# Layer 3 of a four-layer model on 8 cores: expert matmuls over 15 tiles of 128 routed rows in place of all 512 tokens for each of eight experts

## Time and profile before

| | before |
|---|---|
| time, median of three runs | 485.99 us |
| profiled execution, span of its slowest core | 477.4 us |
| PE / VectorE / ScalarE / GpSimd busy | 87% / 67% / 55% / 16% |
| PE's share of the chain that ended last, by the page | 19% |
| up matmuls (L2347) x64 | 31.7 us busy |
| down matmuls (L2358) x224 + x32 | 29.6 + 3.8 us busy |
| granted clock of TensorE, 350 to 365 us and after | 0.50 to 0.61 of full speed, then 1.00 |

### The profile page before, as it was taken

The page is one execution under the profiler, slowest core; times in us unless marked ns, Lnnn a source line. Parts: engine busy times, 40 slices in busy tenths (PEclk is TensorE's granted clock), DMA queues, the critical chain, the costliest instruction groups (busy, mean ns, idle before and its releaser), DMA issues. The chain is left out here.

```text
span 477.4 us, 8553 instructions; the slowest of 8 cores (471.8 to 477.4 us)
## 1 busy us (share of the span) xinstructions
PE 416.6 (87%) x2933; PEld 298.8 (63%) x2958; DVE 321.1 (67%) x806; ACT 263.7 (55%) x663; POOL 75.0 (16%) x146
## 2 busy tenths in 40 slices
PE   3899999999999978998766778888969999999984
PEld 2376657766769647997544656666744567777543
DVE  1579898999884655588594879897344667672117
ACT  3356757766666375666242777888622532225770
POOL 2113343244213102131261000000000000000000
PEclk9999999999999999899899788999977999999999
DMA  5976000000000073000158999999578660000000
GB/s 118 262 177 177 23 22 3 22 24 1 23 23 22 25 198 112 0 1 1 23 158 196 274 242 275 278 280 254 136 225 288 162 89 1 1 1 6 1 0 23
DMA packets 66905, 49.54 MB, mean 104 GB/s; under 512 B 7271, under 2 KB 62619, under 8 KB 66715
## 3 DMA queue, kind: packets, MB, share of 16 engines
q1 hardware_dynamic: 65294, 46.62, 36.8%
q0 software_dynamic: 704, 1.59, 1.5%
q10 hardware_dynamic: 864, 0.79, 0.6%
HBM read 30.81 MB, written 18.09 MB: 102 GB/s over the span
## 5 line engine op out<-in xcount | busy, mean ns | idle before, releaser
L1766 ACT ACTIVATE c_prob<-c_pS,c_low 128x128 f32<-128x128 f32 (+1 forms) x64 | 34.9, 546 | 16.1 <-DVE c_low L1670 16.1
L2277 ACT ACTIVATE d_hid<-d_pX 128x512 f32<-128x512 f32 x32 | 18.9, 599 | 43.8 <-PE d_pX L2347 43.8
L1880 PE MATMUL c_pT<-c_ident,c_prob 128*128 128x128 f32 x160 | 31.3, 297 | 7.9 <-ACT c_probT L1773 4.0
L2347 PE MATMUL d_pX<-d_xnT,wup 128*128 128x512 f32 x64 | 31.7, 608 | 1.0 <-ACT d_hid L2277 1.0
L2358 PE MATMUL d_pX<-d_wdown,d_hid 128*128 128x128 f32 x224 | 29.6, 279 | 0.0
L1026 PE MATMUL a_pG<-a_projected,a_wg 128*128 128x512 f32 x48 | 26.4, 633 | 3.2 <-DVE a_act_in L532 3.1
L2358 PEld LDWEIGHTS d_pX<-d_wdown,d_hid 128*128 128x128 f32 x224 | 27.0, 192 | 1.9 <-issue 1.0
L2296 ACT ACTIVATE d_probT<-d_pX 128x512 f32<-128x512 f32 (+1 forms) x48 | 20.9, 565 | 8.4 <-PE d_pX L2391 5.0
L757 ACT ACTIVATE a_prob<-a_pS,a_low 128x128 f32<-128x128 f32 (+3 forms) x32 | 16.9, 527 | 15.4 <-DVE a_low L544 15.4
L1033 PE MATMUL a_pU<-a_projected,a_wu 128*128 128x512 f32 x48 | 25.1, 604 | 0.1
L2200 DVE TENSOR_REDUCE d_low<-d_pY 128x1 f32<-128x256 f32 (+3 forms) x42 | 19.6, 486 | 7.6 <-PE d_pY L2335 7.5
(11 more groups left out here) (452 smaller groups left out, 1118.9 us busy)
## 6 DMA issues: line engine op xcount, KB each, us to landing
band_dram<-c_prob SPq DMA_DIRECT2D x32, 192.0 KB, 4.3
c_rel<-rel_dram SPq DMA_DIRECT2D x26, 192.0 KB, 4.8
rel_dram<-c_by_place SPq DMA_DIRECT2D x16, 256.0 KB, 4.7
c_band<-band_dram SPq DMA_DIRECT2D x16, 256.0 KB, 4.8
x_all<-x SPq DMA_DIRECT2D x8, 256.0 KB, 5.7
rel_dram<-a_beside SPq DMA_DIRECT2D x8, 256.0 KB, 4.0
ln_rows<-a_ln SPq DMA_DIRECT2D x8, 256.0 KB, 2.3
wup<-L_upT SPq DMA_DIRECT2D x8, 256.0 KB, 6.6
```

The lines of the kernel that those rows point to most:

```text
L1766: act.activation(prob[:, h % 3, at_prob(n):at_prob(n) + k_of(n)], pS[:, n % SB, 0:k_of(n)], ACT.Exp, bias=low[:, n:n + 1], scale=-1.0, acc ...
L1880: last = pe.transpose(pT[:, bank_of["item", n], u * P:(u + 1) * P], prob[:, n // NT % 3, at_prob(n) + u * P:at_prob(n) + (u + 1) * P], ide ...
L2277: act.activation(hid[:, e % 2, c, :], up_bank(n), ACT.Gelu).then_inc(hid_made.sem, 1)
L2347: pe.matmul(up_bank(n), wup[:, e, c * P:(c + 1) * P], xnT[:, :], start=True, stop=True).then_inc(up_ready.sem, 1)
```

```diff
+CHOICES = 2
+
+TILES = (CHOICES * S + E * (P - 1)) // P
...
+                sp.dma_start(kept.by_tile(kept.routed_dram), beside[:, 0:P].unsqueeze(1).to_broadcast([P, TILES, P])).then_inc(cleared, 16)
...
-        weights3 = [(kept.wup[:, e, :], w["L3_upT"][:, e, :]) for e in range(E)] + [(kept.rw[:, :], w["L3_ffn_router_w"]),
+        weights3 = [(kept.rw[:, :], w["L3_ffn_router_w"]),
                     (kept.rb[:, :], w["L3_rb"][0, :].partition_broadcast(P)), (kept.earlier[:, :, :], w["L3_earlier"]),
+                    (kept.above[:, :], w["L3_above"]), (kept.every[:, :], w["L3_every"]),
+                    (kept.tile_at[:, :], w["L3_tile_at"]), (kept.own_row[:, :], w["L3_own_row"]),
                     (kept.gather[:, :], w["gather"]), (kept.wc3[:, :, :], w["L3_wc_rows"])]
...
+        RING, HIDDEN = 5, 3
+        BATCHES = -(-TILES // NT)
+        tiles_of = lambda b: range(b * NT, min((b + 1) * NT, TILES))
         cosq, sinq, cosk, sink = [m.sb(n, [P, S]) for n in ("cosq", "sinq", "cosk", "sink")]
-        lg_sum, wdown = m.sb("lg_sum", [P, NT, E]), m.sb("wdown", [P, E * FC, D])
+        lg_sum, experts = m.sb("lg_sum", [P, NT, E]), m.sb("experts", [P, RING, 2 * FF])
+        wup = lambda j, c: experts[:, j % RING, c * P:(c + 1) * P]
+        wdown = lambda j, c: experts[:, j % RING, FF + c * D:FF + (c + 1) * D]
...
-        hid = m.sb("hid", [P, 2, FC, S])
+        hid = m.sb("hid", [P, HIDDEN, FC, P])
         acc, g_th, g_a = m.sb("acc", [P, NT, D]), m.sb("g_th", [P, NT, D]), m.sb("g_a", [P, NT, D])
         pX, pY = m.ps("pX", [P, 6, S]), m.ps("pY", [P, 2, S])
         X = [pX[:, n, :] for n in range(6)]
-        up_bank = lambda n: X[n % 3]
-        down_bank = lambda e: X[3 + e % 2] if e < E - 1 else pY[:, 1, :]
+        up_bank = lambda j: X[j % 2]
+        turn_bank = X[2]
+        down_bank = lambda b: X[3 + b % 2] if b < BATCHES - 1 else pY[:, 1, :]
...
-        moe = [("up", e, c) for e in range(2) for c in range(FC)] + [("down", 0, t) for t in range(NT)]
-        for e in range(2, E):
-            moe += [("up", e, c) for c in range(FC)] + [("down", e - 1, t) for t in range(NT)]
-        first, last_of = 4 * FC, len(moe) - 2 * FC - 1
-        plan = [("route", 0, 0)] + moe[:first]
+        moe = [("turn", 0), ("up", 0)]
+        for j in range(1, TILES):
+            if j % NT == NT - 1 and j // NT + 1 < BATCHES:
+                moe.append(("turn", j // NT + 1))
+            moe.append(("up", j))
+            if j - 1 < (BATCHES - 1) * NT:
+                moe.append(("down", j - 1))
+        plan = []
         for n in range(ITEMS):
-            plan.append(("score", n, 0))
-            plan += moe[first + (last_of - first) * n // ITEMS:first + (last_of - first) * (n + 1) // ITEMS]
-        plan += [("turn_low", 0, 0)] + moe[last_of:]
+            plan.append(("score", n))
+            plan += moe[len(moe) * n // ITEMS:len(moe) * (n + 1) // ITEMS]
+        plan += [("turn_low", 0)]
...
-                sp.dma_start(wdown[:, :, :], w["L3_downT"]).then_inc(down_loaded, 16)
...
+                def send_made(b):
+                    tiles = slice(tiles_of(b).start, tiles_of(b).stop)
+                    sp.dma_start(kept.by_tile(kept.expert_dram)[:, tiles, :], made[:, tiles, :]).then_inc(made_sent, 16)
+
+                for b in range(BATCHES - 1):
+                    sp.wait_ge(*made_kept.at(b + 1))
+                    send_made(b)
...
+                sp.wait_ge(*last_made_kept.at(1))
+                send_made(BATCHES - 1)
...
+                def read_experts(j):
+
+                    if j >= RING:
+                        pool.wait_ge(*down_ready.at(j - RING + 1))
+                    at = bass.IndirectOffsetOnAxis(ap=expert_row[:, j:j + 1], axis=0)
+                    pool.indirect_dma_start(out=experts[:, j % RING, :], out_offset=None, in_=w["L3_experts"], in_offset=at).then_inc(experts_read[j % RING].sem, 16)
+
+                pool.wait_ge(*slots_made.at(1))
+                for n in range(CHOICES * NT):
+                    at = bass.IndirectOffsetOnAxis(ap=slot[:, n:n + 1], axis=0)
+                    pool.indirect_dma_start(out=kept.routed_dram, out_offset=at, in_=xn[:, n % NT, :], in_offset=None).then_inc(scattered, 16)
+                pool.wait_ge(*expert_rows_made.at(1))
+                for j in range(RING - 2):
+                    read_experts(j)
+                pool.wait_ge(scattered, 16 * CHOICES * NT)
+                for b in range(BATCHES):
+                    tiles = slice(tiles_of(b).start, tiles_of(b).stop)
+                    pool.dma_start(routed[:, tiles, :], kept.by_tile(kept.routed_dram)[:, tiles, :]).then_inc(routed_read[b], 16)
+                for j in range(RING - 2, TILES):
+                    read_experts(j)
+
+                pool.wait_ge(made_sent, 16 * BATCHES)
+                for n in range(CHOICES * NT):
+                    at = bass.IndirectOffsetOnAxis(ap=slot[:, n:n + 1], axis=0)
+                    pool.indirect_dma_start(out=got[:, n, :], out_offset=None, in_=kept.expert_dram, in_offset=at).then_inc(gathered, 16)
...
+                def choose():
+
+                    dve.wait_ge(kept.layer3_read, 16 * kept.layer3_loads)
+                    dve.wait_ge(*lg_ready.at(1))
+                    dve.tensor_tensor(lg_sum[:, :, :], pY[:, 0, 0:NT * E].rearrange("p (t e) -> p t e", t=NT), rb[:, :].unsqueeze(1).to_broadcast([P, NT, E]), ALU.add).then_inc(lg_kept.sem, 1)
+                    dve.wait_ge(*lg_kept.at(1))
+                    other = lg_sum[:, :, :].unsqueeze(2).to_broadcast([P, NT, E, E])
+                    own = lg_sum[:, :, :].unsqueeze(3).to_broadcast([P, NT, E, E])
+                    dve.tensor_tensor(more[:, :, :, :], other, own, ALU.is_gt)
+                    link.then(dve.tensor_tensor(same[:, :, :, :], other, own, ALU.is_equal))
+                    link.then(dve.tensor_tensor(same[:, :, :, :], same[:, :, :, :], earlier[:, :, :].unsqueeze(1).to_broadcast([P, NT, E, E]), ALU.mult))
+                    link.then(dve.tensor_tensor(more[:, :, :, :], more[:, :, :, :], same[:, :, :, :], ALU.add))
+                    link.then(dve.tensor_reduce(rank[:, :, :], more[:, :, :, :], AX.X, ALU.add))
+                    dve.wait_ge(*none_chosen.at(1))
+                    dve.tensor_scalar(chosen[:, 0:NT, :], rank[:, :, :], CHOICES - 0.5, None, ALU.is_lt).then_inc(chosen_made.sem, 1)
+                    for n in range(CHOICES):
+                        last = dve.tensor_scalar(is_choice[:, n, :, :], rank[:, :, :], float(n), None, ALU.is_equal)
+                    link.then(last)
+
+                def place_rows():
+
+                    dve.wait_ge(*placed.at(1))
+                    by_tile = pY[:, 1, 0:(NT + 1) * E].rearrange("p (t e) -> p t e", e=E)
+                    link.then(dve.tensor_scalar(count[:, :], by_tile[:, NT, :], float(P - 1), None, ALU.add))
+                    link.then(dve.tensor_scalar(room[:, :], count[:, :], -P, None, ALU.bitwise_and))
+                    link.then(dve.tensor_tensor(before[:, :, :], room[:, :].unsqueeze(1).to_broadcast([P, E, E]), earlier[:, :, :], ALU.mult))
+                    link.then(dve.tensor_reduce(first_row[:, :], before[:, :, :], AX.X, ALU.add))
+                    link.then(dve.tensor_tensor(row_of[:, :, :], by_tile[:, 0:NT, :], first_row[:, :].unsqueeze(1).to_broadcast([P, NT, E]), ALU.add))
+                    link.then(dve.tensor_tensor(of_choice[:, :, :, :], is_choice[:, :, :, :], row_of[:, :, :].unsqueeze(1).to_broadcast([P, CHOICES, NT, E]), ALU.mult))
+                    link.then(dve.tensor_reduce(slot_at[:, :], of_choice[:, :, :, :].rearrange("p c t e -> p (c t) e"), AX.X, ALU.add))
+                    dve.tensor_copy(slot[:, :], slot_at[:, :]).then_inc(slots_made.sem, 1)
+
+                def place_experts():
+
+                    link.then(dve.tensor_tensor(last_row[:, :], first_row[:, :], room[:, :], ALU.add))
+                    link.then(dve.tensor_tensor(ended[:, :, :], last_row[:, :].unsqueeze(1).to_broadcast([P, TILES, E]), tile_at[:, :].unsqueeze(2).to_broadcast([P, TILES, E]), ALU.is_le))
+                    link.then(dve.tensor_reduce(owner[:, :], ended[:, :, :], AX.X, ALU.add))
+                    link.then(dve.tensor_scalar(of_expert[:, :], owner[:, :], float(E - 1), float(P), ALU.min, ALU.mult))
+                    dve.tensor_scalar(expert_row[:, :], of_expert[:, :], own_row[:, :], None, ALU.add).then_inc(expert_rows_made.sem, 1)
+                    dve.tensor_reduce(ltop[:, :], lg_sum[:, :, :], AX.X, ALU.max, negate=True).then_inc(lg_top.sem, 1)
+
+                choose()
+                place_rows()
+                place_experts()
...
-
-                dve.wait_ge(*lg_ready.at(1))
-                dve.wait_ge(kept.layer3_read, 16 * kept.layer3_loads)
-                link.then(dve.tensor_tensor(lg_sum[:, :, :], pY[:, 0, 0:NT * E].rearrange("p (t e) -> p t e", t=NT), rb[:, :].unsqueeze(1).to_broadcast([P, NT, E]), ALU.add))
```

(207 more changed lines are left out.)

20 lines of the change are left out of this document (17 added, 3 removed).

## The result

The kernel after takes 501.24 us in the median of four runs (497.18 to 503.85), against 486.09 us for the kernel before in the same comparison: the ratio is 1.0328, with a 95% interval of 1.0278 to 1.0377. It is 15 us slower.

What follows compares the result with a forecast made beforehand. TensorE was taken to bound layer 3. Path saving -4, late terms +6, half clock and tail +2 each, layer 2 traffic -1, less about 1 of slack: +4, so 490 us, range 478 to 504.

Steps and rivals of the forecast that it cites:

- TensorE saves 26 us, of which only 4 are on the path, because the rest was filler.: Layer 3: 15 tiles take 31.5 us of TensorE, saving 26 us; 14 + 7 were filler, 4 us saved on the path.
- Terms and first score 6 us late: Layer 3's start: ranking, placing and choosing experts on VectorE ahead of the first rotation delay q and k terms 6 us.
- Weights keep pace over 50 us.: Expert weights grow from 4.2 to 7.9 MB over 50 us and keep pace; otherwise the kernel ends above 500 us.
- Half clock: 2 us.: TensorE idles some 20 us ahead of the scores and 5 us behind them, and may return at half clock: 2 us.
- The trip of the minima, now bare: Row minima's trip, 7 us formerly covered by experts, goes unfilled; by-key scores stay at about 437 to 438 us.
- VectorE's early copy waits behind the gathers, the spread slips 1 to 3 us.: Layer 3's tail: VectorE's copy of the early bank waits behind gathers and mixing; the spread at 463.2 slips 1 to 3 us.
- Less weight traffic in layer 2 may return 1 us.: In layer 2, ahead of the changed layer, less weight traffic may give back 1 us.
- strongest way to the other side: Score stage: with quick scatter and read back, it follows VectorE's 31 us of minima instead of TensorE; kernel ends at 478 us.

## Why the prediction was right in its direction and range, and short in its size

The forecast was 490 us, 4 us slower; the kernel takes 501.24 us, 15 us slower than the 486.09 of before. Main cause: the smaller matmul work is real, but rows and weights that depend on the route come too late, and fetching them costs more than the work saved. With nothing to fetch by route (rows and weights read at the head of the layer, the outputs mixed from a plain read, ranking behind the rotations) the same 15 tiles ran in 472.29 us, 2.2% less than before on the same chip (485.64 us, ratio 0.978), against 3.3% more (ratio 1.033) for the change. The difference, 5.5 points or 26 us, is the price of routing. It holds the fetching itself, the ranking ahead of the rotations and the waits that no tile could fill.

- "TensorE saves 26 us, of which only 4 are on the path, because the rest was filler." The mechanism was right. In the change TensorE stands idle for 23 us ahead of the first score, where experts stood before. Where tiles could fill that wait, the score stage went from 45.4 to 32.8 us, with the first score 28.0 us after the transposes instead of 22.2.
- "Terms and first score 6 us late", by the order on VectorE. The first score came 11.9 us later. Of these, 8.4 are there when the reads of the terms are issued (25.4 us after the transposes instead of 17.0, medians), so the order's price was set too low; the trace of the one core that the forecast went by has the first rotation later than the other cores of before (5.5 us after the transposes, median 3.7). The other 3.5 or so are the DMA queues, which the term left out: with the weights read early and plain, the first score followed its reads by 5.2 us again instead of 8.9. In the kernel that fetches nothing by route, ranking put ahead of the rotations again cost 4.4 us of the whole time; there it held back the tiles and not the terms.
- "Weights keep pace over 50 us." They do in the dense part, where tiles follow at 2.66 us and no matmul waits. They don't at its head: the routed rows took 13 us to land on the slowest core, and TensorE waited for them 6.1 us (3.3 to 7.4 on the eight cores). The prediction had no such wait. With resident weights they landed after 7.4 us instead of 13.8 (medians), and the ratio fell from 1.033 to 1.017: 7.5 us, half of the loss, so this is the step that failed most. The forecast had said that the kernel ends above 500 us if the weights don't keep pace, and it did, but only a part of the way there was theirs.
- "Half clock: 2 us." Dummy matmuls in the waits shortened the score stage by 1.6 us and the by-key stage by 3.7 us on the four cores that have no other stop, so it costs some 5 us there. In the time of the slowest core they gave back 2.3 us, within the intervals, so that this term is neither confirmed nor refuted.
- "The trip of the minima, now bare": right. The stage is 5.2 us instead of 8.1, and TensorE idles 4.8 us in it. But the by-key scores, put at 437 to 438 us as before, began at 449.5 on the slowest core, as all ahead of them was late.
- "VectorE's early copy waits behind the gathers, the spread slips 1 to 3 us." Right on cores 0 to 3: ScalarE waited 1.6 to 1.9 us for the mixed rows before the tanh, and with one plain read in place of the gathers their by-key stage fell from 28.9 to 27.2 us. On the slowest core it was not so: the rows were mixed at 473.6 us, five microseconds before ScalarE came to the tanh at 478.8. There the issue of the gathers did the harm, of which the prediction had nothing: on cores 4 to 7 ScalarE and TensorE stopped for up to 7.6 us while it went on. One plain read in their place removed the stop and 1.0 point, 4.8 us.
- "Less weight traffic in layer 2 may return 1 us." It wasn't seen: the transposes start at 359.4 us instead of 357.7 (medians), and the cores of before lie between 355.7 and 361.8.
- The "strongest way to the other side", quick rows and a stage set by VectorE's 31 us of minima, at 478 us, is nearly what the kernels without routed fetches show: a stage of 32.8 us, and 472 to 477 us.

That 501 us still lies in the range (478 to 504) is in part luck: the stop on cores 4 to 7 was in no term of the sum.

The single gains aren't a sum: 7.5 us (resident weights), 4.8 (a plain read for the gathers), about 3 (sixteen scores ahead of the routed rows), 2.3 (dummy matmuls against the half clock) and 4.4 (ranking behind the rotations) were measured one at a time, the third and fourth within their intervals, and the waits overlap. A kernel with the true routing and all the repairs wasn't tried, and what the eight scatters cost by themselves neither.

## What to carry to other kernels

Before work is cut down, ask what it was doing there: matmuls that fill a wait for other data cost nothing, and replacing them by fewer that depend on a chain through DRAM moves the wait into view, with the half clock behind it. Price a data-dependent path from its first input to its last landing, with every transfer that stands in the queues ahead of it; average bandwidth tells nothing of the first one. And compare the stage on all cores, as what sets the time may be a stop that half of them don't have.

## What the runs showed of the hardware

- An indirect DMA of 128 rows kept GpSimd for 0.94 to 1.50 us, and in a series gathers of 512-byte rows started 1.21 to 1.27 us apart, reads of 4 KB rows of weights 1.22 to 1.33, scatters 1.23 to 1.79 (all cores of the kernel after); a plain transfer of the same queue took 0.54 us to issue for a tile of 2 KB and 0.83 for one of 256 KB.
- The first 256 KB of routed rows landed 12.8 to 14.6 us after their issue where three indirect reads of weights had been issued ahead of them and two behind, and after 6.5 to 8.8 us without these reads.
- While eight gathers were issued, ScalarE and TensorE stopped for 4 to 7.6 us on cores 4, 5 and 7, with smaller gaps on core 6 and none on cores 0 to 3. On cores 5 and 7 they went on within 0.1 us of the end of the last issue, on core 4 before it; with sixteen scores ahead, ScalarE on cores 4 and 5 stopped for 9.9 and 10.2 us and went on 2.1 and 2.4 us after it. The Trainium skill's page "Runtime: NRT & Kernel Launch", section "Instruction fetch mechanics", says that a sequencer fetches its next block of instructions through a DMA queue of its own, mostly hidden. On core 7 the trace has one such packet of 0.02 MB between 455 and 472 us, but the cores that didn't stop have one or two in that window as well. Whether ScalarE waited for it is open, and no run tested it.
